# Sums of the strip products taken earlier on VectorE, the first network layers spread over more strips, and adjacency rows loaded in 512 KB pieces

**Trace summary.** How to read it: one execution, slowest core, us unless ns; L and a number is a source line. 1 busy time by engine, 2 the same in 40 slices (tenths; PEclk the granted TensorE clock), 3 DMA queues, 4 the chain that set the end, 5 groups by cost and what they waited for, 6 DMA issues and landing times. The chain is left out here.

```text
span 1382.7 us, 28702 instructions
## 1 busy us (share of the span) xinstructions
PE 1297.5 (94%) x11759; PEld 1137.2 (82%) x11759; DVE 913.7 (66%) x2929; ACT 495.1 (36%) x845; POOL 79.3 (6%) x107
## 2 busy tenths in 40 slices
PE   4977899999999999999999999999699999899995
PEld 3867789899888888888888888887588888788885
DVE  5959997793666666454445435442878878978784
ACT  3633345443232322266766671112133330000000
POOL 2200000000000000001001101110000000000000
PEclk9989999999999999999999999999899999999998
DMA  9856889885011100211111031113011100211110
GB/s 324 291 177 193 270 304 315 267 259 177 27 43 36 39 17 21 88 35 46 32 31 47 31 106 39 40 35 106 20 38 36 36 16 19 59 33 46 32 43 18
DMA packets 85752, 131.07 MB, mean 95 GB/s; under 512 B 9344, under 2 KB 47392, under 8 KB 84592
## 3 DMA queue, kind: packets, MB, share of 16 engines
q1 hardware_dynamic: 83280, 120.24, 26.9%
q0 software_dynamic: 2336, 8.94, 2.1%
HBM read 105.85 MB, written 23.30 MB: 93 GB/s over the span
## 5 line engine op out<-in xcount | busy, mean ns | idle before, releaser
L1654 PE MATMUL ps<-RR,GH 128*128 128x264 f16 (+1 forms) x3072 | 687.6, 275 | 6.7 <-DVE GH L1046 3.2
L1654 PE MATMUL ps<-RR,AT 128*128 128x264 f16 (+1 forms) x3072 | 687.6, 275 | 0.0
L1654 PEld LDWEIGHTS ps<-RR,GH 128*128 128x128 fp8e4 x3072 | 300.3, 98 | 50.2 <-issue 3.7
L1654 PEld LDWEIGHTS ps<-RR,AT 128*128 128x128 fp8e4 x3072 | 300.6, 98 | 43.8
L1358 ACT ACTIVATE AT<-ps 128x1024 uint8<-128x1024 bf16 x128 | 130.6, 1023 | 172.9 <-PE ps L1578 172.8
L692 DVE TENSOR_SCALAR STG<-F1R,F2N 128x256 uint8<-128x256 f32 x640 | 174.8, 347 | 0.0
L1630 PE MATMUL ps<-RR,AT 128*128 128x256 f16 x1024 | 130.5, 283 | 21.6 <-DVE EV L657 18.8
L1433 ACT ACTIVATE EV<-ps 128x264 f32<-128x264 f32 x128 | 42.6, 384 | 281.5 <-PE ps L1654 249.2
L1468 ACT ACTIVATE AT<-AT,COL 128x2048 fp8e4<-128x2048 uint8 x64 | 126.0, 1993 | 13.4 <-PE ps L1654 13.4
L1630 PEld LDWEIGHTS ps<-RR,AT 128*128 128x128 fp8e4 x1024 | 100.8, 101 | 36.3 <-DVE EV L657 19.6
L1809 PE MATMUL ps<-AT,RR 128*128 128x256 fp8e4 x1024 | 125.7, 275 | 0.1
(11 more groups left out here) (232 smaller groups left out, 1201.5 us busy)
## 6 DMA issues: line engine op xcount, KB each, us to landing
STG<-in_adj_dram SPq DMA_DIRECT2D x128, 256.0 KB, 4.2
BUF<-in_adj_dram SPq DMA_DIRECT2D x128, 256.0 KB, 4.1
r_s<-AT POOLq DMA_DIRECT2D x8, 528.0 KB, 6.3
RR<-r_s SPq DMA_DIRECT2D x2, 2112.0 KB, 8.1
ax_s<-EV SPq DMA_DIRECT2D x16, 256.0 KB, 3.7
BUF<-in_x_dram SPq DMA_DIRECT2D x32, 128.0 KB, 2.2
ra_s<-AT POOLq DMA_DIRECT2D x1, 2112.0 KB, 8.9
RR<-ra_s SPq DMA_DIRECT2D x2, 1056.0 KB, 5.3
```

The costliest lines, as they stand in the source:

```text
L1654: ins = pe.matmul(ps[banks[it][g]][:, 0:width], left(s, jb, it) if g else GHf[:, s % 2, o:o + D], right[jb // 16][:, jb % 16, g * width:(g ...
```

**Timings so far.**

| | us |
|---|---|
| median of 3 (lowest, highest) | 1386.1 (1382.81, 1387.67) |
| the profiled execution's own time | 1386.05 |
| its span | 1382.7 |
| TensorE busy | 1297.5 (94%) |
| VectorE busy | 913.7 (66%) |
| ScalarE busy | 495.1 (36%) |
| TensorE's mean granted clock | 0.985 |
| adjacency load of 256 KB, issue to landing | 4.2 and 4.1 (median) |

**Task.**

```python
h = relu(layernorm(x))
# layer 0: U = softmax(where(adj > 0, leaky_relu(h@a_top + (h@a_low).T), -9e15)), used twice
feat = shrink(x, U @ h, U);  x = x + combine(feat, U @ feat, h0)
# layer 1: the first 350 neighbours of each row, tanh(1) each
x = x + relu(new_adj @ (tanh(h @ W_proj + b_proj) @ W_gcn) + b_gcn)
# layer 2: two three-layer networks on adjacency products, merged
out1 = net(2*adj@h, W1, b1);  out2 = net((2+eps)*adj@x2, W2, b2)
x = x + concat(out1, out2) @ Wm.T + bm
# layer 3: attention over adj with scores of h and of input2, times input2
x = x + (0.5 * softmax(...) * adj.sum(1) + 0.5 * adj) @ input2
```

**Modification.** Every `combine_x` of strips 0 to 13 moves to an earlier place in VectorE's order, and `combine_x(0)` goes ahead of the work on x. The transpose of F1 moves from the start of strip 3 to three quarters of strip 2. In the stage of the small networks, their layers are put at other steps of strips 2 to 5, and ScalarE's `hidden(0)` goes behind `nets(1)`. The ring of adjacency pieces has four places of 512 KB (4 KB of each of 128 rows) in the same 2 MB in which it had eight of 256 KB (2 KB of each row); a place is loaded again once both of its halves have been transposed. Arithmetic and bytes are the same. The list of semaphores, left out here, loses `rows_in4` to `rows_in7`.

```diff
--- before.py
+++ after.py
@@ -32,9 +32,9 @@
 HW = 16 * RW
 LATE = 12
 LATE_PACE = [2, 2] + [1] * 12 + [0, 0]
-COMBINED = {2: (6,), 3: (7,), 4: (8,), 6: (9,), 7: (10,), 8: (11,), 10: (12,), 11: (13,)}
+COMBINED = {3: (8,), 4: (9,), 6: (10,), 7: (11,), 8: (12,), 10: (13,)}
 EXPS_AT = (4, 4)
-F1_STRIP = 3
+F1_STRIP = 2
 HOOKS_B = (9, 11, 14)
 HOOKS_1 = (10, 14, 19)
 BANKS_A = ((2, 3), (4, 5))
...
@@ -180,6 +180,7 @@
         XIN = BUF[:, 0:768].rearrange("p (k i d) -> p k i d", i=2, d=D)
         T4 = BUF[:, 768:1280].rearrange("p (k d) -> p k d", d=D)
         WA, WB, ST32 = (BUF[:, 1280 + 256 * k:1536 + 256 * k].rearrange("p (i d) -> p i d", d=D) for k in range(3))
+        pieces = lambda q: STG[:].rearrange("p (b a) n -> p b (a n)", a=2)[:, q % 8 // 2, :] if q % 8 < 4 else BUF[:, (q % 8 - 4) * 512:(q % 8 - 2) * 512]
         piece = lambda q: STG[:, q % 8, :] if q % 8 < 4 else BUF[:, (q % 8 - 4) * 512:(q % 8 - 3) * 512]
         GHf = GH[:].bitcast(FP8)
         ATf = AT[:].bitcast(FP8)
@@ -285,11 +286,10 @@
 
             def rows(s, q):
 
-                cp, it, cc = q // 4, q % 4 // 2, q % 2
-                c = 2 * cp + cc
+                cp, it = q // 4, q % 4 // 2
                 if s * 16 + q >= 8:
-                    sp.wait_ge(sm("rows_used"), s * 16 + q - 7)
-                ld(piece(q), adj_rows[s, it, :, c * 512:(c + 1) * 512], f"rows_in{q % 8}")
+                    sp.wait_ge(sm("rows_used"), s * 16 + q - 6)
+                ld(pieces(q), adj_rows[s, it, :, cp * 1024:(cp + 1) * 1024], f"rows_in{q // 2 % 4}")
 
             def store_ax(s):
                 sp.wait_ge(sm("ax_ready"), 2 * s + 2)
@@ -297,14 +297,14 @@
                 ld(ax_d[:, s, :, :], EVx[:, s % 2, :].rearrange("p (k n) -> p k n", n=SW), f"ax_stored{s % 2}")
 
             ld(by_strip(PY), two_rows(y), "y_in")
-            for q in range(4):
+            for q in range(0, 4, 2):
                 rows(0, q)
             for k in range(2):
                 ld(by_strip(PX2)[:, 8 * k:8 * k + 8, :], two_rows(x2)[:, 8 * k:8 * k + 8, :], f"x2_in{k}")
             for s in range(S):
-                for q in range(4 if s == 0 else 0, 16):
+                for q in range(4 if s == 0 else 0, 16, 2):
                     rows(s, q)
-                    if (s, q) == (0, 15):
+                    if (s, q) == (0, 14):
                         ld(by_strip(PX), two_rows(x), "x_in")
                     if q == 8 and s >= 3:
                         store_ax(s - 3)
@@ -636,6 +636,16 @@
             v.sync()
             ts(VARP, MVP[:, :, 1], EPS, None, ALU.add).then_inc(sm("var_made"), 1)
 
+            def combine_x(s):
+
+                dve.wait_ge(sm("ax_high"), 2 * s + 2)
+                hi = EVx[:, s % 2, 0:SW].rearrange("p (i d) -> p i d", d=D)
+                for it in range(2):
+                    stt(hi[:, it, :], ps[2 + 2 * (s % 2) + it][:, D:2 * D], 1.0 / LO, hi[:, it, :], ALU.mult, ALU.add)\
+                        .then_inc(sm("ax_ready"), 1)
+
+            combine_x(0)
+
             vec = lambda k: A3[:, k, :].unsqueeze(1).broadcast_to([128, T, D])
             dve.wait_ge(sm("a3_in"), 48)
             v.did(tt(PX, PX, BCAST(MVP[:, :, 0]), ALU.subtract))
@@ -648,16 +658,8 @@
             v.do(tt(PU, PX, vec(0), ALU.mult))
             red(F1[:], PU, AX.X, ALU.add).then_inc(sm("f1_done"), 1)
             dve.wait_ge(sm("f1_done"), 1)
-
-            def combine_x(s):
-
-                dve.wait_ge(sm("ax_high"), 2 * s + 2)
-                hi = EVx[:, s % 2, 0:SW].rearrange("p (i d) -> p i d", d=D)
-                for it in range(2):
-                    stt(hi[:, it, :], ps[2 + 2 * (s % 2) + it][:, D:2 * D], 1.0 / LO, hi[:, it, :], ALU.mult, ALU.add)\
-                        .then_inc(sm("ax_ready"), 1)
-
-            combine_x(0)
+            combine_x(1)
+
             v.do(tt(PU, PX, vec(1), ALU.mult))
             red(lt(4), PU, AX.X, ALU.add).then_inc(sm("scores_made"), 1)
             dve.wait_ge(sm("scores_made"), 1)
@@ -670,7 +672,6 @@
             v.did(ts(F2N[:, 1, :], lt(5), -1.0, None, ALU.mult))
             dve.wait_ge(sm("f1_ps"), 1)
             dve.tensor_copy(FT, ps[7][0:T, 0:D]).then_inc(sm("f1t_made"), 1)
-            combine_x(1)
             dve.wait_ge(sm("maxima_all"), 1)
             v.sync()
             v.do(scales(AMG, SG))
@@ -726,6 +727,7 @@
                 ts(GHI[:, s % 2, :], AT[:, s * SB:(s + 1) * SB].bitcast(I32), POSITIVE[0], every(POSITIVE[1]),
                    ALU.logical_shift_right, ALU.bitwise_and).then_inc(sm("taken"), 1)
 
+            combine_x(2)
             code(0, range(CH))
             dve.wait_ge(sm("exps_made"), 1)
 
@@ -776,11 +778,12 @@
             extras(lt(16), lt(17), homes_a)
             v.did(ts(lt(16), lt(16), HS * LO, None, ALU.mult))
             v.do(ts(lt(17), lt(17), HS * LO, None, ALU.mult))
-            combine_x(2)
+            combine_x(3)
             columns(PX, 0, lt(16), homes_a)
+            combine_x(4)
             columns(PX, 1, lt(17), homes_a)
             dve.engine_nop().then_inc(sm("ra_made"), 1)
-            combine_x(3)
+            combine_x(5)
 
             c = lambda k: col(C0 + k)
             dve.wait_ge(sm("coefs_made"), 1)
@@ -800,14 +803,14 @@
             v.do(ts(col(AX2), col(AX2), -1.0, None, ALU.mult))
 
             code(1, range(CH))
-            combine_x(4)
+            combine_x(6)
             dve.wait_ge(sm("ra_stored"), 16)
             dve.wait_ge(sm("v_code"), 16)
             extras(lt(18), lt(19), homes_3)
             for k in (18, 19):
                 v.do(ts(lt(k), lt(k), col(SY), LO, ALU.mult, ALU.mult))
             columns(PY, 0, lt(18), homes_3)
-            combine_x(5)
+            combine_x(7)
             columns(PY, 1, lt(19), homes_3)
             dve.engine_nop().then_inc(sm("r3_made"), 1)
 
@@ -1525,9 +1528,11 @@
 
             for s in range(S):
                 sums(s)
-                if s > 0:
+                if s > 1:
                     hidden(s - 1)
                 nets(s)
+                if s == 1:
+                    hidden(0)
             evacuate("3", 0, 0, BANKS_3[0])
             hidden(S - 1)
             evacuate("3", 0, 1, BANKS_3[1])
@@ -1571,7 +1576,7 @@
                     pe.wait_ge(sm("at_ready"), s * 8 + (r - 1))
                 for cc in range(2):
                     q = cp * 4 + it * 2 + cc
-                    pe.wait_ge(sm(f"rows_in{q % 8}"), s * 32 + 16 * (q // 8 + 1))
+                    pe.wait_ge(sm(f"rows_in{q // 2 % 4}"), s * 32 + 16 * (q // 8 + 1))
                     rows = piece(q).bitcast(BF16).rearrange("p (k c i two) -> p k i c two", k=2, i=2, two=2)
                     for b in range(4):
                         o = (cc * 4 + b) * D
@@ -1599,7 +1604,7 @@
                 opened = [(k, c8) for c8 in range(8) for k in range(2)] + [(2, c8) for c8 in range(8)]
                 done = 0
                 for k, c8 in opened if s == 0 else cross if s == S - 1 else line:
-                    if done == 0 and s == F1_STRIP:
+                    if done == 96 and s == F1_STRIP:
                         f1_transposed()
                     if s == 0 and k == 0 and c8 % 2 == 0:
                         if c8 == 0:
@@ -1794,10 +1799,14 @@
 
             def hooks_2(s):
                 if s == 2:
-                    return {2: layer(0, 0), 4: layer(0, 1), 6: layer(0, 2), 8: last_out(0),
-                            10: layer(1, 0), 12: layer(1, 1), 14: layer(1, 2)}
+                    return {1: layer(0, 0), 3: layer(0, 1), 5: layer(0, 2), 7: last_out(0),
+                            9: layer(1, 0), 11: layer(1, 1), 13: layer(1, 2)}
                 if s == 3:
-                    return {0: row(0), 2: last_out(1), 4: layer(2, 0), 7: layer(2, 1), 10: layer(2, 2), 11: row(1), 14: last_out(2)}
+                    return {1: row(0), 3: last_out(1), 8: layer(2, 0), 11: layer(2, 1), 13: row(1), 14: layer(2, 2)}
+                if s == 4:
+                    return {0: last_out(2), 6: layer(3, 0), 8: layer(3, 1), 11: row(2), 12: layer(3, 2), 15: last_out(3)}
+                if s == 5:
+                    return {3: layer(4, 0), 6: layer(4, 1), 8: row(3), 9: layer(4, 2), 13: last_out(4)}
                 return {2: layer(s - 1, 0), 5: layer(s - 1, 1), 8: row(s - 2), 9: layer(s - 1, 2), 13: last_out(s - 1)}
 
             pe.wait_ge(sm("w8t_ready"), 2)
```

More of the change, by code:

```diff
@@ L89 @@
 SEMAPHORES = """
-y_in x2_in0 x2_in1 xin0 xin1 x_in vec_in a3_in w_in rows_in0 rows_in1 rows_in2 rows_in3 rows_in4 rows_in5 rows_in6 rows_in7 rows_used at_ready consts_made
+y_in x2_in0 x2_in1 xin0 xin1 x_in vec_in a3_in w_in rows_in0 rows_in1 rows_in2 rows_in3 rows_used at_ready consts_made
 ranges_made range_t ranges_top ranges_all scales_made rx_high rxx_high rx_ready rxx_ready var_made rstd_made h_made f1_done f1_ps f1t_made scores_made
```

**Forecast.** The prediction took TensorE to bound the kernel before and after. From 1386.1 us it took 21 us net for the adjacency stage and 1 us for the networks, giving about 1364 us, between 1356 and 1373.

**Outcome.** The edit saved 1.4% of the run time.

The changed kernel took 1365.67 us, the median of 4 runs (1364.21 to 1367.35), and the kernel before 1384.52 us in the runs beside it. The ratio is 0.9862, with a 95% interval from 0.9837 to 0.9886: about 1.4% or 19 us faster. The profiled execution after took 1364.76 us, with a span of 1360.4 us where it was 1382.7 us before.

A forecast was written before the change was run, and what follows sets the result against it.

The forecast's parts named there:

- The main cause: Adjacency stage: TensorE stands still three times because VectorE takes a finished bank late; these 18.8 us go with the sums moved.
- The clock: Adjacency stage: after such waits TensorE runs at a lower clock, which adds some 6 us that the change wins back.
- the prediction's two losses: Lower clock after two TensorE waits: 3.3 us lost with 52 matmuls in 8 us against 88, 1.2 us with 75.
- The chain of VectorE: F1's copy stops waiting 10.5 us; coding begins near 95.5 instead of 105.6 us, preparation ends near 181 instead of 187.4.
- a late load of F1: Milder miss in the adjacency stage: F1 loaded late lengthens the new wait and leaves 1370 us.
- The new wait: TensorE reaches strip 9's transposes near 178 us, ahead of that memory's release, and waits some 4 us.
- The sum of the stage: Adjacency stage: 25 us of waits and low clock go, a new wait of some 4 us comes; net 21 us.
- The larger pieces: Adjacency ring: 512 KB pieces carry the same bytes and both halves are transposed together anyway, so they give nothing.
- The feared starving of the transposes: Slower case: refilling by 512 KB costs an assumed 0.25 us at each of 128 pairs, 32 us, ending near 1396 us.
- The small networks: Network stage: 11.0 us of waits for VectorE's row copy; outputs placed one or two steps later recover 1 or 2 us.

**Why the prediction was right.**

The forecast of 1364 us, 1356 to 1373, held: the kernel took 1365.67 us. The forecast was a gain of 22 us from 1386.1 us; measured was one of 19 us from 1384.52 us, the median of the kernel before in the runs beside it.

**The main cause.** TensorE stood still three times in the adjacency stage, 18.8 us in all, because VectorE took a finished PSUM bank late, at a fixed place of its order of work. With only the sums and the transpose of F1 moved, and the adjacency pieces and the networks as before, these waits were gone and the kernel took 1365.67 us, at a ratio of 0.9859 to the kernel before (0.9832 to 0.9886), where the whole change has 0.9862. That the two medians agree to the last digit is chance. The first sum counts most: moved alone, it gave a ratio of 0.9923. The prediction read the cause from one line of TensorE's waits, and it was the right one. What the earlier transpose of F1 gives by itself no run shows.

**The clock.** The prediction added about 6 us, because TensorE executed 52 matmuls in the 8 us that held the end of the longest wait, where it executes 88 later. After the change it executes 90 in that stretch, at a granted clock of 1.00 instead of 0.60. The first of the prediction's two losses, 3.3 us, is 0.4 us too high, since TensorE was still waiting for that long in these 8 us, and the third wait, of 4.1 us, was followed by 75 matmuls in 8 us at 0.84, as the second had been by 75 at 0.83. Over the whole adjacency stage the 3072 transposes and products took 337.3 us before (durations added up, of which some overlap), 333.3 us with only the sums and F1's transpose moved, and 329.6 us with the whole change. So 4.0 to 7.7 us came back, and some 6 us was a fair size. When only the first sum was moved, the low clock moved with the wait that remained, to 108 to 116 us at 0.57. The granted clock has two levels, 1.2 and 2.4 GHz, and 0.57 is a mean over both. The Trainium skill, "TensorE: Matmul & The Clock Gate", section "HAM oscillation — how this bites in real kernels", tells of this cost, a pause that puts the array back to the slow level, so that the next burst starts cold. The trace agrees: in the adjacency stage the waits of 7.2 to 7.6 us are each followed by a stretch with a mean from 0.57 to 0.83, before the change and with the first sum moved alone, and in the changed kernel the stretches from 60 to 180 us, which hold no wait for VectorE, are all at 1.00. Shorter waits went either way. Two waits for adjacency of 2.0 and 1.4 us left the clock of the changed kernel at 1.00 from 148 to 156 us; with only the sums and F1's transpose moved, one of 2.5 us there went with 0.79.

**The chain of VectorE.** The prediction said that VectorE's copy of F1 would stop waiting for TensorE (10.5 us), so that the coding starts about 10 us earlier, and the second preparation ends near 181 us. The copy came 10.7 us earlier. The coding began 6.5 us earlier only, at 99.05 and not 95.5 us, because F1's way to DRAM and back took 12.5 us after the issue of its store (86.53 to 99.05) instead of 8.3. With the 256 KB pieces kept and the sums and F1's transpose moved it took 8.4 us, and the coding began at 96.02 us. This step was too optimistic by 3 to 4 us for the changed kernel. The prediction feared a late load of F1 for its effect on the new wait; the load was late, and the effect did not come, for a reason told next: VectorE waited less for finished banks further on, 2.3 us up to that wait where it waited 7.4 us with the 256 KB pieces. ScalarE was released for strip 9 at 183.6 us. The prediction put the earlier copy of F1 down to the transpose in strip 2. With the first sum moved alone and the transpose still at the start of strip 3, the copy came 10.8 us earlier and waited 0.53 us, so the earlier start of strip 3 was enough for it.

**The new wait.** Forecast near 178 us with some 4 us, it came at 180.5 us with 4.2 us, and the wait was the one named: TensorE reached strip 9's transposes before VectorE had given up the memory that strip 9 uses. Its size was partly luck. The prediction took the end of VectorE's preparation (181 us) and TensorE's arrival (178 us) as two times of their own, and both came some 2.5 us late. They are tied: in the middle of that preparation VectorE takes the sum of strip 7, for which it now waits 2.3 us, and from there (171.35 us) its own work puts the release at 183.6 us and TensorE's work puts its arrival at 180.5 us. With only the sums and F1's transpose moved, VectorE waited 1.5 us for the same sum, until 173.51 us, and everything behind it came 2.2 us later, with the same 4.2 us of wait. So a late F1 did not reach this wait, as VectorE still had 2.3 us to spare at the sum of strip 7. What sets the wait is the work that stands behind this sum on either engine; no run here moved the sum by itself. From 180 to 188 us TensorE was busy for 3.83 us at a mean clock of 0.79 and executed 26 matmuls, where 91 in 8 us would have made 44. That is 1.5 us more, which the sum had left out.

**The sum of the stage.** 21 us were forecast. With only the sums and F1's transpose moved the stage ended 20.6 us earlier (344.0 to 323.4 us), and with the whole change 24.0 us earlier. In the kernel with the sums and F1's transpose alone, the waits make 14.6 us of it (18.8 gone, 4.2 new) and the faster transposes and products 4.0 us. What the 3.4 us between the two kernels are stays open. With the large pieces TensorE waited 8.6 us for adjacency instead of 11.1 us and the transposes and products took 3.7 us less, while the first transpose started 1.4 us later. But kernels with the 256 KB pieces differ about as much among themselves: with only the network steps changed the stage ended at 342.0 us, 2.0 us before that of the kernel before, and the waits for adjacency were 9.5 us instead of 11.2 us, with the same code in this stage.

**The larger pieces.** The prediction gave them nothing. That term was too small, as far as the pieces alone go: they made the kernel before faster by 0.24% (ratio 0.9976, 0.9965 to 0.9987), some 3 us. Beside the moved sums the times show nothing of it, as 0.9862 for the whole change and 0.9859 without the large pieces cannot be told apart with their intervals of 0.25% to either side. Where these 3 us come from when the pieces are changed alone stays open, because the profiled execution took 1387.27 us, 4 us above the median. The feared starving of the transposes did not happen: TensorE waited 8.6 us for adjacency with the whole change and 9.4 us with the pieces alone, and 11.2 us before.

**The small networks.** The prediction gave them 1 to 2 us, and this step failed. Alone they gave a ratio of 0.9997 (0.9983 to 1.0010), and their stage took 196.6 us instead of 195.4 us. It had been right that the 11.0 us in which a network's last matmuls wait for VectorE's copy of a row of scores come from VectorE's coding of whole strips between two such copies. But the step took VectorE's chain to stay where it was while these matmuls came later. The same change put ScalarE's `hidden(0)`, from whose result VectorE makes the first of these rows (`diag_made`), behind the layers of strip 1, and with it the chain starts later: counted from the start of the stage, the first `diag_made` came 3.9 us later and the copies that end the two long waits 0.7 us later. 1.8 us of new waits for VectorE used up most of the 2.6 us won on ScalarE, and the wait for the row copy stayed at 11.1 us. The 196.6 us themselves say little, as kernels with the old steps took 195.4 to 196.2 us. The steps without the move of `hidden(0)` were not run.

**From the profile to the times.** The profiled spans differ by 22.3 us, the measured times by 19 us with an interval of 3 us to either side. Of the 24.0 us of the first stage, 1.6 us were lost between 791 and 909 us to a lower clock (0.95 from 800 to 820 us). The matmuls there took 113.9 us instead of 112.6 us. The kernels with only the ring or only the first sum changed show the same 113.9 us, those with only the sums or only the networks 112.6 us, so it is not tied to one part of the change.

**What to carry to other kernels.**

When an in-order engine holds a short instruction that frees a buffer behind long work of its own, compare when its input was ready with when it ran. Here 0.5 us of work stood behind 27 us that did not need it, and moving it cost nothing. Moving the first sum alone brought 10 us, its own 7.6 us of wait and some 3 us at the low clock behind it. None of that was lost again at the later waits (12.0 us for the two, 11.3 us before), because VectorE's chain had itself waited for TensorE and moved ahead with it, by 10.8 us. Then look for what the faster engine reaches next, for instance memory that is still in use, and take the price of that from the sum. A short instruction that is placed early, in front of long work, can also make that work wait: here the sum of strip 7 held VectorE for 2.3 us, and what TensorE needed next stood behind it.

**What the runs showed of the hardware.**

Larger pieces of the adjacency load made two other transfers slower that had not changed. The table gives the median us from issue to landing of the sixteen 256 KB stores of sums, and the time from the issue of F1's store to the coding that needs F1 loaded again, which happens once in each profile.

| kernel | stores of sums | F1 to DRAM and back |
|---|---|---|
| before | 3.7 | 8.3 |
| sums alone, 256 KB pieces | 3.8 | 8.4 |
| networks alone, 256 KB pieces | 3.6 | 9.2 |
| first sum alone, 256 KB pieces | 3.7 | 8.6 |
| ring alone, 512 KB pieces | 5.4 | 10.8 |
| whole change, 512 KB pieces | 5.6 | 12.5 |

The sides do not overlap. Not every transfer shows this: GpSimd's one store of 2112 KB landed in 8.9 to 9.2 us beside the 256 KB pieces, and in 8.1 us (pieces alone) and 11.3 us (whole change) beside those of 512 KB. The Trainium skill, "DMA: Bandwidth & Descriptors", section "Queues, rings and completion order", says that each engine takes turns between its queues and changes only between packets. By that rule, a small transfer of GpSimd's would wait behind larger units of the adjacency's once each row's piece has 4 KB instead of 2 KB. The direction of the last column agrees (8.3 to 9.2 against 10.8 and 12.5 us), but the stores of sums share SyncE's own queue with the adjacency, and no run here separates the turns from what is queued ahead.
